# Attention heads: the next head's projection one slot later, and reciprocals stored tile by tile

**Trace summary.** One profiled execution on the slowest core, in us unless ns is written; L12 is line 12 of the kernel. 1 busy time (PEld: TensorE's weight loads), 2 busy tenths in 40 slices (PEclk: granted clock), 3 DMA queues, 4 the chain that ended last, 5 costly groups with the idle time before them and its releaser, 6 DMA issues. The chain is left out here.

```text
span 447.7 us, 6588 instructions; the slowest of 8 cores (444.6 to 447.7 us)
## 1 busy us (share of the span) xinstructions
PE 419.9 (94%) x2301; PEld 326.5 (73%) x2301; DVE 362.7 (81%) x580; ACT 323.0 (72%) x508; POOL 215.2 (48%) x182
## 2 busy tenths in 40 slices
PE   6979999999989999999999999999999999989993
PEld 5556788887856878878787887878875776734782
DVE  6799999986568989899998989899955966974512
ACT  4599999994558878887887888788854962584321
POOL 3569999996142334344454435435514302194101
PEclk9999999999699999999999999999999999999998
DMA  5996300000000101112101122211000000000001
GB/s 118 296 198 109 74 19 1 1 0 2 0 0 5 21 25 24 26 24 26 24 8 17 26 24 25 24 25 25 2 0 2 0 1 0 2 1 0 1 0 23
DMA packets 13955, 13.43 MB, mean 30 GB/s; under 512 B 8482, under 2 KB 9698, under 8 KB 13922
## 3 DMA queue, kind: packets, MB, share of 16 engines
q1 hardware_dynamic: 11618, 6.72, 8.8%
q0 software_dynamic: 2304, 6.29, 6.4%
HBM read 14.82 MB, written 0.29 MB: 34 GB/s over the span
## 5 line engine op out<-in xcount | busy, mean ns | idle before, releaser
L1144 DVE TENSOR_TENSOR heads_PTl<-heads_T_ps,heads_PTh 128x512 fp32r<-128x512 f32 x128 | 83.5, 685 | 10.1 <-ACT heads_PTh L1039 10.1
L1139 DVE CUSTOM_DVE_ANT_0 heads_neg<-layer_S_ps,program_mask 128x1024 f32<-128x1024 f32 x64 | 77.7, 1218 | 10.1 <-PE layer_S_ps L941 9.1
L1039 ACT ACTIVATE heads_PTh<-heads_T_ps 128x512 fp32r<-128x512 f32 x128 | 69.1, 589 | 21.8 <-PE heads_T_ps L953 21.6
L1048 ACT ACTIVATE heads_P<-heads_neg,heads_nmax 128x1024 f32<-128x1024 f32 x64 | 74.0, 1157 | 13.3 <-DVE heads_nmax L1139 10.8
L276 POOL TENSOR_TENSOR first_y<-first_y,first_e 128x1024 f32<-128x1024 f32 x32 | 75.7, 2416 | 8.2 <-ACT first_e L589 8.2
L941 PE MATMUL layer_S_ps<-heads_x_cols,heads_y_st 128*128 128x512 f32 x256 | 70.7, 399 | 3.4 <-DVE heads_y_st L1102 2.5
L953 PE MATMUL heads_T_ps<-program_ident,heads_P 128*128 128x128 f32 x512 | 68.4, 274 | 1.9 <-DVE heads_PTl L1144 1.9
L953 PEld LDWEIGHTS heads_T_ps<-program_ident,heads_P 128*128 128x128 f32 x512 | 59.4, 140 | 12.8 <-DVE heads_PTl L1144 4.8
L941 PEld LDWEIGHTS layer_S_ps<-heads_x_cols,heads_y_st 128*128 128x128 f32 x256 | 47.1, 188 | 18.7 <-DVE heads_y_st L1102 5.6
L964 PE MATMUL heads_O_ps<-heads_PTh,heads_x_rows 128*128 128x512 f32 x128 | 56.6, 442 | 0.0
L964 PE MATMUL heads_O_ps<-heads_PTl,heads_x_rows 128*128 128x512 f32 x128 | 50.6, 395 | 0.0
(11 more groups left out here) (393 smaller groups left out, 796.4 us busy)
## 6 DMA issues: line engine op xcount, KB each, us to landing
program_adjT<-in_adjT_dram POOLq DMA_DIRECT2D x8, 512.0 KB, 9.5
heads_rB<-row_dram SPq DMA_DIRECT2D x14, 256.0 KB, 4.3
program_mask<-in_adj_dram POOLq DMA_DIRECT2D x8, 256.0 KB, 17.9
program_wT<-in_WhT_dram SPq DMA_DIRECT2D x2, 256.0 KB
program_w_twice<-in_L_gnn_Wh_dram SPq DMA_DIRECT2D x2, 256.0 KB
program_x<-in_x_dram SPq DMA_DIRECT2D x1, 256.0 KB, 2.9
first_y<-in_HT_dram SPq DMA_DIRECT2D x1, 256.0 KB, 4.5
first_y<-in_xT_dram SPq DMA_DIRECT2D x1, 256.0 KB, 5.3
```

The source lines that it names most:

```text
L1039: act.activation(PTh[n % 4][:, :], t_bank(t_item(n // 8, n % 8))[:, :], ACT.Copy).then_inc(pt_hi, 1)
L1048: act.activation(P[c % 2][:, i % 4, :], neg[i % 2][:, :], ACT.Exp, bias=nmax[:, i % 2, :], scale=-1.0, accum_out=den[c % 2][:, i % 4:i % 4 ...
L1139: dve.tensor_tensor_reduce(neg[i % 2][:, :], S_ps[r % 2][:, :], k.mask[:, i, :], -1.0, 3.0e38, ALU.add, ALU.min, nmax[:, i % 2, :]).then_i ...
L1144: dve.tensor_tensor(PTl[n % 4][:, :], t_bank(t_item(n // 8, n % 8))[:, :], PTh[n % 4][:, :].bitcast(F32), ALU.subtract).then_inc(pt_lo, 1)
```

**Timings so far.**

- median of 3 runs: 449.73 us (449.68 to 450.09)
- profiled execution: 449.41 us, span 447.7 us
- PE / DVE / ACT busy, whole span: 94% / 81% / 72%
- PE / DVE / ACT busy in 204 to 228 us (heads stage): 23.37 / 21.97 / 19.69 us
- granted clock in that window: 1.00
- store of the reciprocals, issue to landing, median: 2.4 us
- broadcast load rB, issue to landing, median: 4.3 us

**Reference program.**

```python
def gat_layer(x, graph, W, b):
    h = x @ W
    s = jnp.einsum('bnd,bmd->bnm', h, h) * graph
    s = jnp.where(s == 0.0, NEG_INF, s)
    a = jax.nn.softmax(s, axis=2)
    return jnp.einsum('bnm,bmd->bnd', a, h) + b
heads = jax.vmap(lambda W, b: gat_layer(flow_x, graph, W, b))(Wh, bh)
x = jax.nn.leaky_relu(cat, negative_slope=0.01)     # cat: the heads side by side
out = gat_layer(x, graph, W_out, b_out)
```

**Modification.** The projection of the next head follows the scores of the slot with index 6 instead of index 5 (Y_POS 7 instead of 6), on TensorE, ScalarE and VectorE alike. The store of the reciprocals writes them to DRAM tile by tile (all 128 rows of tile 0, then of tile 1, and so on), which makes each piece one 4-byte element; before, the four values of a partition lay together. The broadcast load is the same. The product then reads rB in the order of O's columns, where it read with a stride of four elements before.

```diff
-        Y_POS = 6
+        Y_POS = 7
...
-                sp.dma_start(k.row_dram[c % 2].rearrange("(p q) -> p q", q=4), rden[c % 2][:, :]).then_inc(k.row_stored, 16)
+                sp.dma_start(k.row_dram[c % 2].rearrange("(q p) -> p q", q=4), rden[c % 2][:, :],
+                             allow_slow_non_contiguous=True).then_inc(k.row_stored, 16)
...
-                    if i == 5 and u < HEADS - 1:
+                    if i == Y_POS - 1 and u < HEADS - 1:
                         project(u + 1, y_item(u))
...
-                    if i == 5 and u < HEADS - 1:
+                    if i == Y_POS - 1 and u < HEADS - 1:
                         take_hi(u + 1, y_item(u))
...
-                    dve.tensor_tensor(att[:, :].rearrange("f (q p) -> f q p", q=4), O_ps[:, :].rearrange("f (q p) -> f q p", q=4),
-                                      rB[c % 2][:, :].rearrange("f (p q) -> f q p", q=4), ALU.mult).then_inc(att_done, 1)
+                    dve.tensor_tensor(att[:, :], O_ps[:, :], rB[c % 2][:, :], ALU.mult).then_inc(att_done, 1)
...
-                if s < SLOTS and i == 5 and u < HEADS - 1:
+                if s < SLOTS and i == Y_POS - 1 and u < HEADS - 1:
                     take_lo(u + 1, y_item(u))
```

**Estimate beforehand.** TensorE bounds the eight-head stage, VectorE close behind (23.37 and 21.97 of 24.00 us). Some 4.7 of 5.6 us lost at projections come back, the product's 5.7 us not added and the store hidden: 445.0 us, range 443.3 to 447.5.

**Effect.** Change in run time: +49.8%.

The changed kernel takes 674.18 us (median of 4 runs, 671.37 to 676.3) against 449.71 us before (449.64 to 450.09) on the same chips: a ratio of 1.4985, 95% interval 1.4924 to 1.5046. Its profiled execution took 673.09 us, with a span of 671.4 us.

The account below looks back on a forecast made before the run.

Parts of the forecast that it names:

- the projection: TensorE, once per head: the wait costs about 0.8 us for each of seven projections, 5.6 us; some 4.7 come back.
- the product over O: On VectorE: falls from 1092 to about 686 ns; 14 times 0.4 us is 5.7 us, counting only through the projection's waits.
- a store of 3 to 5 us, which stays hidden: Store of the reciprocals to DRAM: 512 pieces of 4 bytes take 3 to 5 us, against 2.4 us before, without delaying the product.
- The slack: Between store and broadcast done, at 223.1 us, and the product's start at 227.49 us: 4.3 us.
- the way to the other side: Small pieces take over 4.3 us more, 14 chunks stall about 0.5 us each, giving 452 us; chance of slower 0.07.

**Why the prediction was wrong, and what was right in it.**

The forecast was 445.0 us; the kernel took 674.18 us. The main cause is the store of the reciprocals in 512 pieces of 4 bytes packed into 2 KB of DRAM. With that store alone put back to 128 pieces of 16 bytes, and all else of the change kept, the kernel took 442.83 us: the store costs 231 us.

- **Steps that held: the projection.** The forecast said that moving the next head's projection away from the slot of the product would give back about 4.7 us of 5.6. With only the projection moved the kernel took 443.15 us against 449.84 us before, a ratio of 0.9852 (0.9835 to 0.9869). That is 6.7 us, for seven projections 0.96 us each, where the forecast counted 0.8 us lost and not all of it back: the wait was sized a little low. From one projection to the next, VectorE's subtraction came every (293.6 - 140.1) / 6 = 25.6 us before and every (290.0 - 142.3) / 6 = 24.6 us with the projection moved and the product in order.
- **Also held: the product over O.** It was to fall from 1092 ns to about 686 and not to count by itself. It fell to 680 to 691 ns. With the 16-byte store, the kernel took 442.83 us with the product in order and 443.15 us without, no measurable difference. The 5.7 us of VectorE time were not on the path.
- **The step that failed: "a store of 3 to 5 us, which stays hidden".** The store took 9.6 us on core 0 and some 21 us on its neighbour, core 1, where 16-byte pieces land in 2.5 us. The load behind it was left at its old 4.3 us, as a term that the change doesn't touch; core 0's took 17.4 us. The estimate of the store counted pieces, as though four times as many could only cost a small multiple. The trace shows that moving the pieces was not the cost: all 528 packets had left the DMA engines 1.7 us after the issue, and the rest was waiting for the store's completion.
- **Where the pieces land decides it.** In the kernel with the 16-byte store an added store of the same 512 4-byte pieces, waited for in the same way, landed in 8.3 us on core 0 and raised the time from 442.83 to 512.17 us when packed into 2 KB. With 512 bytes from one piece to the next it landed in 4.0 us on the slowest core and the time was 442.93 us. With 64 bytes from one to the next it landed in 2.9 to 5.6 us, at the median of each core. So 4-byte writes were slow side by side and not 64 bytes apart; what lies between, and whether sharing a short stretch or falling into 2 KB in all is what counts, wasn't tried. These three are single runs, told apart by the landings as well as by the times. The Trainium skill (page "DMA: Bandwidth & Descriptors", section "Specifications") gives 512 bytes as the least transfer for full rate, with a read-modify-write below it. By that rule all these stores are small ones, yet 16-byte pieces side by side landed in 2.5 us, 4-byte pieces apart in 2.9 to 5.6 us and 4-byte pieces side by side in 8.3 us: being under 512 bytes doesn't by itself make a store this slow.
- **Reading the row back made it much worse.** With the 4-byte store kept but rB loaded from another row (stored in 16-byte pieces as well), the kernel took 499.58 us, and core 0's load fell from 17.4 to 3.4 us. So of the 231 us about 57 go with the slow store (69 by the added packed store), and about 175 with loading from the row that it writes. A slow load on one core came while its neighbour's store was pending. Where the stores of two neighbours started within 0.15 us, both took 17 us or more and both loads were quick. That the added store had a part in those 175 us wasn't excluded, and the mechanism inside the memory is not shown.
- **The slack was read rightly, its end wrongly.** The forecast counted 4.3 us between the end of the load and the product. That is right, and it named the way to the other side: small pieces over 4.3 us slower, and the product waiting for them. But it priced that as a stall of about 0.5 us a chunk, 452 us in all. A store and load of 27 us, though, are longer than the whole 12.8 us of a chunk. The next chunk's reciprocals come right behind this chunk's product on VectorE, and their store with them. So the round trip of one chunk could not overlap the next: 28.7 us a chunk, VectorE idle for 216.1 us in all ahead of the product. The other 231 - 216 = 15 us of the loss lie beside these waits. In the pauses TensorE's granted clock fell (from 1.00, 2.4 GHz, to 0.50, 1.2 GHz, in a 13 us stretch with 0.07 us of matmuls), and the score matmuls averaged 447 ns instead of the 396 of the kernel with the 16-byte store. That the clock makes up the 15 us is likely and wasn't tested.

**What to carry to other kernels.**

A wait that is hidden by slack needs a bound on the new duration from a measurement of the same kind, not from a scaled count. A transposing store whose pieces are single elements side by side in DRAM has no near relative in a trace of 16-byte pieces, so measure it alone first, or keep the runs contiguous and pay for the order on an engine that has time: here the strided product cost nothing measurable. Ask also what the next round trip waits for; if it starts behind the consumer of this one, an overrun is paid in full, once per turn.

**What the runs showed that I had not expected.**

- 512 writes of 4 bytes into 2 KB took 8 to 21 us to be confirmed, and 2.9 to 5.6 us when each stood 64 bytes from the next. On the slowest core the DMA engines carried nothing of the store for 19 of its 21 us, so their busy share doesn't show it; only the gap between the store's issue and the load's does.
- One core's load of its own row slowed to 17.4 us while its neighbour's store was unconfirmed, although the cores exchange no data. The slower store of a pair took 21 us where the quicker took 9 to 10. It looks as if each pair paid for both stores in every chunk; no run with only one core of a pair active has tested that.
- A 0.4 us shorter VectorE instruction, 14 times, changed the time by 0.3 us or nothing, on an engine that was busy for 92% of the stage; moving the projection, with its 1.2 us subtraction, by a slot gave 6.7 us.
